# The last image's dispatch work in another order: copies ahead of statistics, maxima behind the last sums, the experts' first turn ahead of the row maxima

## The chip, the cores and the metric

One Trainium2 chip, all 8 of its cores. Each core runs the same program on 8 of the 64 images; the cores exchange nothing. The metric is the device time of the slowest core in microseconds, median of 3 runs. Everything is f32. Engines are named as in the profile: PE (TensorE), DVE (VectorE), ACT (ScalarE), POOL (GpSimd), SP (the DMA queue of SyncE).

## The reference, cut to what matters

A small vision tower: patches to 196 tokens of width 192, a test-time-training layer, a mixture of 4 experts, a causal attention with sinks, and at the end a soft mixture of experts with 64 experts of 16 slots each (1,024 slots). The change touches only the passage from the attention of the last image into the soft mixture:

```python
logits = jnp.einsum('bmd,npd->bmnp', x, phi_n)
D = jax.nn.softmax(logits, axis=1)                           # over the tokens: fills the slots
C = jax.nn.softmax(logits.reshape(bsz, m, n * p), axis=-1)   # over all slots: mixes them back
Xs = jnp.einsum('bmd,bmnp->bnpd', x, D)
hdn = _layernorm(Xs, ln_g[:, None, :], ln_b[:, None, :])
hdn = gelu(jnp.einsum('bnpd,ndh->bnph', hdn, w1) + b1[:, None, :])
Ys = jnp.einsum('bnph,nhd->bnpd', hdn, w2) + b2[:, None, :]
Y = jnp.einsum('bsd,bms->bmd', Ys.reshape(bsz, n * p, d), C)
```

## The kernel before, in words

The kernel is written engine by engine. Every engine has one stream of instructions in an order set by hand, and semaphores join the streams; an engine whose next instruction waits holds everything that stands behind it. The token stages come first, then attention and dispatch of one image after another (a body per image), then a tail that finishes image 7 (n = 7), then the experts in 16 steps of 4.

The tail is where the change lies. It takes the 1,024 slots of image 7 in four quarters q = 0 to 3 of 256 slots. Per quarter:

- PE `logits` (L1553) writes logits with slots on partitions; DVE `col_peaks` (L1902) takes their maximum; ACT `d_exp` copies the logits into `mix_weights` and takes the exponential of them (L1734, L1737).
- PE `turn_weights` (L1569) turns these to tokens on partitions; DVE `d_weights_out` (L1921) copies them from PSUM to SBUF, into one of two buffers.
- PE `slot_sums` (L1599) multiplies them with the tokens into one of two PSUM banks (0 and 1). It waits for `d_weights_out` of its quarter, and for `slot_norm` of the quarter two before, whose bank it takes.
- DVE `slot_stats` (L1931 to L1940, 8 small instructions), POOL `slot_root` (L1355, L1369) and ACT `slot_norm` (L1747) normalise the slots. SP stores the quarter to DRAM (L1341). Once quarter 0 is stored, SP loads the slot rows x of expert steps 0 and 1 (L2113) back from DRAM; once quarter 3 has been issued, those of steps 2 and 3.

Besides, the softmax over all slots needs a maximum for each token: DVE `tokens_max` (L1910, for q = 1, 2, 3, then L1914 into `max_all`), PE `turn_max` (L1578), DVE `rows_max` (L1964, and L1968 into `diag_max`), PE `spread_max` (L1585), DVE `less_row_max` (L1976), ACT `mix_exp` (L1755). The weights so made are first needed much later, when the experts' outputs are mixed; the first one to wait for `less_row_max` is PE ahead of the second output of expert step 0, because it takes the PSUM bank (7) that `spread_max` wrote.

An expert step k: PE `turn(k)` (L2228 to L2232) turns x(k) into PSUM banks 2 and 3; DVE `take_xT(k)` (L2376, L2380) copies it out with gain and shift; PE `hidden(k)` (L2250, L2256) is the first layer, into banks 4, 5, 0, 1; ACT takes the gelu (L2358); PE `output(k)` (L2281) is the second layer; DVE copies it (L2398). `turn(k + 1)` waits for `take_xT(k)`, and stands ahead of `hidden(k)` on PE. So the stream of PE runs turn(0), turn(1), hidden(0), turn(2), hidden(1), output(0), and so on. `hidden(0)` also waits for `slot_norm` of quarters 2 and 3, whose banks it takes. SP loads weights and x four steps ahead, each when PE has done with the buffer; the weights of step 4 are issued when `hidden(0)` is done. From step 6 on, mixes (L2290) stand between the outputs.

Of the kernel before, what the change touches and what calls it, by code (L numbers as in the profile page):

```python
# [17 lines left out]
IMAGES = ALL_IMAGES // CORES  # L18
# [86 lines left out]

Image = namedtuple("Image", "n b turn")
AttentionPool = namedtuple("AttentionPool", "body root")
AttentionTensor = namedtuple("AttentionTensor", "body tail fold_shift turn_x project_v project_qk turn_qk turn_last_qk scores turn_scores values")
AttentionScalar = namedtuple("AttentionScalar", "body tail xnT_out v_out qkT_out weights_exp weightsT_out y_raw_out sink_exp")
AttentionVector = namedtuple("AttentionVector", "body tail fold_shift layernorm normalise rotate_terms rotate_sums qkT_half qkT_last peaks weightsT_last sink_shift")  # L110
Attention = namedtuple("Attention", "load clear clear_rows prepare prepare_squares prepare_roots sync gpsimd tensor scalar vector "
                       "all_attended slots_taken slots_stored rows_taken")
Experts = namedtuple("Experts", "sync gpsimd tensor scalar vector")
# [12 lines left out]
def token_stages(nc, a, H, ident, ps, attention, slots_dram, attention_memory, late, out):  # L126
# [153 lines left out]
    experts = experts_combine_stage(nc, late, a, H, ps, ident, mix_weights, slots_dram, weights, attention, out)  # L280
# [115 lines left out]
    def _(pe):  # L396
# [237 lines left out]
        for m in range(1, IMAGES):  # L634
            att.body(m)
        att.tail()
        experts.tensor(pe)

    @block.scalar
    def _(act):  # L640
# [122 lines left out]
    def _(dve):  # L763
# [272 lines left out]
        for m in range(1, IMAGES):  # L1036
            att.body(m)
        att.tail()
        experts.vector(dve)

    block_ctx.close()

# [8 lines left out]
QUARTERS = 4  # L1051
# [4 lines left out]
def attention_dispatch_stage(nc, ctx, a, H, ident, ps):  # L1056
# [328 lines left out]
    def tensor(pe):  # L1385
# [187 lines left out]
        def turn_max(n):  # L1573

            pe.wait_ge(max_all_done, n + 1)
            pe.wait_ge(d_exp_done, n * 4 + (1 if n == IMAGES - 1 else 3))
            for t in range(TT):
                mm = nc.tensor.transpose(ps[0:TP, TURN, t * 128:(t + 1) * 128], max_all[:, t * TP:(t + 1) * TP], ident[:])  # L1578
            mm.then_inc(turn_psum, 1)

        def spread_max(n):

            pe.wait_ge(diag_done, n + 1)
            for t in range(TT):
# [57 lines left out]
        def tail():  # L1642

            n = IMAGES - 1
            turn_back(n)
            spread_max(n - 1)
            slot_sums(n - 1, 2)
            turn_y(n)
            project(n)
            slot_sums(n - 1, 3)  # L1650
            d_turn_x(n)
            for q in range(QUARTERS - 1):
                logits(n, q)
            turn_weights(n, 0)
            logits(n, 3)
            turn_weights(n, 1)
            slot_sums(n, 0)
            turn_weights(n, 2)
            slot_sums(n, 1)
            turn_weights(n, 3)  # L1660
            slot_sums(n, 2)
            turn_max(n)
            slot_sums(n, 3)
            spread_max(n)

        return AttentionTensor(body, tail, fold_shift, turn_x, project_v, project_qk, turn_qk, turn_last_qk, scores, turn_scores, values)

    def scalar(act, mix_weights):

# [133 lines left out]
    def vector(dve, mix_weights):  # L1803
# [138 lines left out]
        def layernorm(n, own):  # L1942

            layernorm_dve(nc, dve, own, H, n, stats, mv, veps, veps_done)
# [77 lines left out]
        def tail():  # L2022

            n = IMAGES - 1
            attended(n, Steps(dve, att_steps, n * ATT_STEPS))
            less_row_max(n - 1)
            slot_stats(n - 1, 2)
            add_residual(n)
            d_layernorm(n, Steps(dve, d_front_steps, n * FRONT_STEPS))
            d_normalise(n)  # L2030
            slot_stats(n - 1, 3)
            for q in range(QUARTERS - 1):
                col_peaks(n, q)
            d_weights_out(n, 0)
            col_peaks(n, 3)
            slot_stats(n, 0)
            d_weights_out(n, 1)
            d_weights_out(n, 2)
            slot_stats(n, 1)
            tokens_max(n, 1)  # L2040
            d_weights_out(n, 3)
            slot_stats(n, 2)
            tokens_max(n, 2)
            tokens_max(n, 3)
            rows_max(n)
            slot_stats(n, 3)
            less_row_max(n)

        return AttentionVector(body, tail, fold_shift, lambda n: layernorm(n, Steps(dve, front_steps, n * FRONT_STEPS)), normalise,
                               rotate_terms, rotate_sums, qkT_half, qkT_last, peaks, weightsT_last, sink_shift)  # L2050

    return Attention(load=load, clear=clear, clear_rows=clear_rows, prepare=prepare, prepare_squares=prepare_squares, prepare_roots=prepare_roots,
# [71 lines left out]
def experts_combine_stage(nc, ctx, a, H, ps, ident, mix_weights, slots_dram, weights, attention, out):  # L2124
# [92 lines left out]
            pool.wait_ge(scaled, n + 1)  # L2217
            nc.gpsimd.tensor_tensor(acc[:, n, 1, 0:D], acc[:, n, 1, 0:D], H[:, n, D:2 * D], ALU.add).then_inc(res_done[1], 1)

    def tensor(pe):  # L2220

        def turn(k):

# [82 lines left out]
            mix(n, n, (ST - 2,), True, False)  # L2306

        turn(0)
        for k in range(STEPS_E):
            if k + 1 < STEPS_E:  # L2310
                turn(k + 1)
            hidden(k)
            for at in mixes_at(k, 0):
                mix_round(at)
            if k > 0:
                output(k - 1, 0)
            for at in mixes_at(k, 1):
                mix_round(at)
            if k > 0:
                output(k - 1, 1)  # L2320
# [43 lines left out]
            act.wait_ge(rden_done, n + 1)  # L2364
            nc.scalar.activation(acc[:, n, 1, 0:D], acc[:, n, 1, 0:D], ACT.Copy, scale=rden[:, n, 1:2]).then_inc(scaled, 1)

    def vector(dve):

        def take_xT(k):

# [68 lines left out]

        dve.wait_ge(vectors_in, 16)  # L2440
        take_xT(0)
        for k in range(STEPS_E):
            if k == 1:
                attention.slots_stored(dve)
                for b in range(Y_BUFS):
                    nc.vector.memset(y_tile[b][:, :, D:], 1.0)
            if k + 1 < STEPS_E:
                take_xT(k + 1)
            for at in mixes_at(k, 0):
                add_mix(at)  # L2450
# [154 lines left out]
```

## Time and profile before

| what | us |
| --- | --- |
| median of 3 runs (765.22 to 782.31) | 767.01 |
| the profiled execution | 768.91 |
| its span on the slowest core, core 0 | 766.7 |
| spans of the other cores | 757.4 to 763.5 |
| PE busy, share of the span | 90% |
| DVE, ACT, POOL busy | 59%, 41%, 23% |
| `turn_max` of image 7 starts on core 0 | 552.93 |
| `hidden(0)` starts on core 0 | 563.01 |

The span runs from the first to the last instruction of core 0; what lies around it, 768.91 - 766.7 = 2.2 us, is launch and end. In a timeline row stand the start, the time from the first start to the last end of the merged instructions, engine, line, operation, tiles, their number, and in brackets how long the engine had been idle and what ended that.

### The profile page before, as it was taken

Reading aid. Unit: us, or ns where it says so; the run is one execution under the profiler, and the core shown is the slowest. Engines: PE = TensorE matmul, PEld = TensorE weight load, DVE = VectorE, ACT = ScalarE, POOL = GpSimd, SP = SyncE. Lnnn points to the kernel's source line nnn. Section 1 sums busy time; section 2 is a strip of 40 time slices with the busy share of each in tenths; the row PEclk is TensorE's granted clock in tenths of the full one; section 3 lists DMA queues with packets and bytes.
Section 4 is the critical chain, followed back from the end, with each engine's and each line's share of the span. In section 5 each row is a group of like instructions: output and inputs, shape, how many; then the busy total and the mean of one; then the engine's idle time right before and its main releaser. Section 6 shows DMA issues by size and latency. Waiting matters only on the chain.

```text
span 766.7 us, 13595 instructions; the slowest of 8 cores (757.4 to 766.7 us)
## 1 busy us (share of the span) xinstructions
PE 693.3 (90%) x5160; PEld 608.2 (79%) x5160; DVE 454.2 (59%) x1416; ACT 311.8 (41%) x854; POOL 173.0 (23%) x174
## 2 busy tenths in 40 slices
PE   4579999999988989999999999997789989999995
PEld 3358888888877867888878888776779979999995
DVE  5347656766665355888888888867543323433326
ACT  1133333334321533666667566575333322232311
POOL 2352574345412000111211111011100111001112
PEclk9778999999979877999999999999879999999999
DMA  9200000000000054000101010010756999999522
GB/s 199 63 1 12 12 0 11 12 1 1 1 1 0 1 166 154 2 37 8 42 1 44 1 43 12 32 43 1 236 174 154 269 278 315 295 279 279 112 62 63
DMA packets 44858, 65.50 MB, mean 85 GB/s; under 512 B 2641, under 2 KB 35191, under 8 KB 44504
## 3 DMA queue, kind: packets, MB, share of 16 engines
q1 hardware_dynamic: 35210, 58.19, 26.5%
q10 hardware_dynamic: 9584, 6.45, 4.2%
q8 instruction: 41, 0.67, 0.4%
q14 instruction: 23, 0.19, 0.1%
HBM read 50.84 MB, written 7.50 MB: 76 GB/s over the span
## 4 chain that ended last, share of the span: by engine, by line
PE 61%; DVE 21%; POOL 6%; ACT 4%; DMA 4%; issue 3%; SPq 0%; POOLq 0%; DVEq 0%; ACTq 0%
PE psum L2281 7%; PE psum L2250 5%; PE psum L2290 5%; PE psum L1553 5%; PE psum L1599 4%; PE psum L1409 4%; PE psum L440 3%; PE psum L527 3%; PE psum L2256 3%; DMA expw_x<-slots 3%; PE psum L541 3%; PE psum L1479 2%; PE psum L1466 2%; ACT ad_weights L1700 2%; POOL tm_zrstd L332 2%
## 5 line engine op out<-in xcount | busy, mean ns | idle before, releaser
L2358 ACT ACTIVATE exp_hid<-psum,expw_vectors 128x128 f32<-128x128 f32 x192 | 51.4, 399 | 113.3 <-PE psum L2256 113.3
L1700 ACT ACTIVATE ad_weights<-psum,ad_npk 98x98 f32<-98x98 f32 x192 | 56.2, 397 | 30.3 <-DVE ad_npk L1846 30.2
L1355 POOL TENSOR_TENSOR ad_s_rstd<-ad_s_veps,ad_mhalf 128x2 f32<-128x2 f32 x32 | 22.8, 712 | 180.7 <-DVE ad_s_veps L1940 180.7
L2214 POOL TENSOR_TENSOR exp_y_tile<-exp_y_tile,exp_b 128x768 f32<-128x768 f32 x14 | 23.2, 1677 | 155.1 <-DMA exp_y_tile<-exp_y 155.1
L527 PE MATMUL psum<-tm_m_xnT,tm_moe 97*96 97x196 f32 (+1 forms) x256 | 56.8, 377 | 0.0
L2398 DVE COPY exp_y<-psum 128x384 f32<-128x384 f32 x32 | 17.9, 558 | 60.6 <-PE psum L2281 60.6
L1553 PE MATMUL psum<-ad_d_xnT,ad_phi 96*128 96x196 f32 x256 | 51.0, 345 | 0.6 <-ACT ad_d_xnT L1727 0.6
L1599 PE MATMUL psum<-ad_d_xn,ad_d_weights 98*128 98x193 f32 x256 | 49.9, 338 | 1.6 <-DVE ad_d_weights L1921 1.6
L527 PEld LDWEIGHTS psum<-tm_m_xnT,tm_moe 97*96 97x96 f32 (+1 forms) x256 | 47.2, 190 | 3.2 <-issue 0.3
L541 PE MATMUL psum<-tm_moe,tm_hidT 97*98 97x192 f32 (+1 forms) x256 | 47.3, 326 | 1.1 <-DVE tm_logits L882 1.1
L332 POOL TENSOR_TENSOR tm_zrstd<-tm_zvar,tm_mhalf 98x24 f32<-98x24 f32 x8 | 33.3, 4163 | 64.6 <-DVE tm_zvar L777 64.6
L1599 PEld LDWEIGHTS psum<-ad_d_xn,ad_d_weights 98*128 98x128 f32 x256 | 42.7, 194 | 5.4 <-issue 2.3
L2290 PE MATMUL psum<-exp_y_tile,mix_weights 128*98 128x193 f32 x256 | 46.3, 330 | 0.7 <-DVE exp_acc L2415 0.7
L2281 PE MATMUL psum<-expw_w,exp_hid 128*128 128x192 f32 x264 | 46.1, 328 | 0.0
L1553 PEld LDWEIGHTS psum<-ad_d_xnT,ad_phi 96*128 96x128 f32 x256 | 43.2, 196 | 2.1 <-ACT ad_d_xnT L1727 0.8
L541 PEld LDWEIGHTS psum<-tm_moe,tm_hidT 97*98 97x98 f32 (+1 forms) x256 | 41.3, 164 | 4.3 <-issue 4.1
L2281 PEld LDWEIGHTS psum<-expw_w,exp_hid 128*128 128x128 f32 x264 | 43.2, 190 | 0.5
L2290 PEld LDWEIGHTS psum<-exp_y_tile,mix_weights 128*98 128x98 f32 x256 | 41.0, 165 | 2.3 <-issue 1.0
L440 PE MATMUL psum<-tm_w_in,tm_xnT 96*98 96x384 f32 (+3 forms) x128 | 38.8, 452 | 2.1 <-DVEq L976 2.1
L1843 DVE TENSOR_REDUCE ad_peak<-psum 98x9 f32<-98x882 f32 x32 | 34.4, 1075 | 8.6 <-PE psum L1470 8.6
L1747 ACT ACTIVATE ad_slot_in<-psum,ad_s_shift,ad_s_rstd 128x192 f32<-128x192 f32 x64 | 29.7, 526 | 23.4 <-POOL ad_s_shift L1369 23.4
L2250 PE MATMUL psum<-exp_xT_a,expw_w 128*128 128x128 f32 x288 | 37.7, 292 | 0.7 <-ACT exp_hid L2358 0.7
(247 smaller groups left out, 1493.9 us busy)
## 6 DMA issues: line engine op xcount, KB each, us to landing
expw_w<-in_soft_w SPq DMA_DIRECT2D x23, 1152.0 KB, 14.4
exp_w<-in_soft_w SPq DMA_DIRECT2D x9, 1152.0 KB, 13.0
expw_x<-slots SPq DMA_DIRECT2D x16, 384.0 KB, 11.8
exp_y_tile<-exp_y ACTq DMA_DIRECT2D x64, 96.0 KB, 8.2
slots<-ad_slot_in SPq DMA_DIRECT2D x7, 768.0 KB, 3.3
tm_xp<-in_patches SPq DMA_DIRECT2D x8, 196.0 KB, 2.4
out<-exp_acc SPq DMA_DIRECT2D x8, 147.0 KB
tm_moe<-in_moe SPq DMA_DIRECT2D x1, 1155.0 KB
```

The costliest lines, as they stand in the source:

```text
L332: nc.gpsimd.tensor_tensor(out[:], x[:], mhalf[:, 0:x.shape[1]], ALU.pow).then_inc(done, 1)
L440: mm = nc.tensor.matmul(o, xnT[f.b][0:K, c, t * TP:(t + 1) * TP], w_in[0:K, c, lo:hi], start=c == 0, stop=c == 1)
L527: mm = nc.tensor.matmul(HB[e % 2][0:DP, o * TOKENS:(o + 1) * TOKENS], w_1[0:K, c, e, o * DP:(o + 1) * DP], m_xnT[0:K, c], start=c == 0, st ...
L541: mm = nc.tensor.matmul(YB[0:TP, t * D:(t + 1) * D], hidT[e][0:K, c, t * TP:(t + 1) * TP], w_2[0:K, c, e], start=c == 0, stop=c == 1)
L1553: mm = nc.tensor.matmul(ps[0:128, cols_bank(n, q), s * TOKENS:(s + 1) * TOKENS], phi[:, c, (2 * q + s) * 128:(2 * q + s + 1) * 128], d_xnT ...
L1599: mm = nc.tensor.matmul(ps[0:128, sums_bank(n, q), s * (D + 1):(s + 1) * (D + 1)], d_weights[q % 2][:, t, s * 128:(s + 1) * 128], d_xn[n % ...
L1700: ins = nc.scalar.activation(weights[:, j, columns], ps[0:TP, j, columns], ACT.Exp, bias=npk[:, h, t:t + 1])
L1843: nc.vector.tensor_reduce(peak[:, group, 2:2 + CAUSAL // TP], ps[0:TP, 0:GH, 0:CAUSAL].rearrange("p h (b k) -> p h b k", k=TP), AX_X, ALU. ...
L2250: nc.tensor.matmul(out_at(m, e), w_1[k % W1_BUFS][:, e, m * 128:(m + 1) * 128], xT_a[k % 2][:, e], start=m == 0, stop=False, skip_group_ch ...
L2281: mm = nc.tensor.matmul(ps[0:ROWS, bank, parity * D:(parity + 1) * D], hid[k % 2][:, m, e], w_2[k % W2_BUFS][:, e, m], start=m == 0, stop= ...
L2290: mm = nc.tensor.matmul(ps[0:TP, bank, t * (D + 1):(t + 1) * (D + 1)], mix_weights[:, n, tile, tokens], y_tile[tile % Y_BUFS][:, n], start ...
L2358: ins = nc.scalar.activation(hid[k % 2][:, m, e], ps[0:128, HIDS[e], m * ROWS:(m + 1) * ROWS], ACT.Gelu, bias=b_1[:, k * GE + e, m:m + 1])
```

## The change

Three engines' orders are changed for the last image only; no instruction is added or taken away.

- PE: `turn_max` goes behind the last `slot_sums`, and `spread_max` goes behind the experts' `turn(0)`.
- DVE: `d_weights_out(1)` goes ahead of `slot_stats(0)`; `tokens_max(1)`, which stood between the statistics of quarter 1 and the copy of quarter 3, goes behind `slot_stats(2)`, together with the other two; `slot_stats(3)` goes ahead of `rows_max`; `less_row_max` goes behind the experts' `take_xT(0)`.
- ACT, POOL and SP keep their orders.

```diff
@@ tensor, experts
-        experts.tensor(pe)
+        experts.tensor(pe, att.spread_max)
@@ vector, experts
-        experts.vector(dve)
+        experts.vector(dve, att.less_row_max)
@@ PE tail
             slot_sums(n, 1)
             turn_weights(n, 3)
             slot_sums(n, 2)
+            slot_sums(n, 3)
             turn_max(n)
-            slot_sums(n, 3)
-            spread_max(n)
@@ DVE tail
                 col_peaks(n, q)
             d_weights_out(n, 0)
             col_peaks(n, 3)
+            d_weights_out(n, 1)
             slot_stats(n, 0)
-            d_weights_out(n, 1)
             d_weights_out(n, 2)
             slot_stats(n, 1)
-            tokens_max(n, 1)
             d_weights_out(n, 3)
             slot_stats(n, 2)
-            tokens_max(n, 2)
-            tokens_max(n, 3)
+            for q in range(1, QUARTERS):
+                tokens_max(n, q)
+            slot_stats(n, 3)
             rows_max(n)
-            slot_stats(n, 3)
-            less_row_max(n)
@@ PE experts
         turn(0)
+        spread_max()
         for k in range(STEPS_E):
             if k + 1 < STEPS_E:
                 turn(k + 1)
@@ DVE experts
         take_xT(0)
+        less_row_max()
         for k in range(STEPS_E):
```

## Rows read from the trace of the kernel before

**Rows 1.** The page, part 1: busy us, share, instructions of each engine
```profile
PE 693.3 (90%) x5160; PEld 608.2 (79%) x5160; DVE 454.2 (59%) x1416; ACT 311.8 (41%) x854; POOL 173.0 (23%) x174
```

**Rows 2.** Timeline of PE, core 0, the same stretch
```profile
546.12 1.58 PE L1599 MATMUL psum<-ad_d_xn,ad_d_weights 98*128 98x193 f32 x8 [1.56 <-DVE ad_d_weights L1921]
...
547.98 1.48 PE L1599 MATMUL psum<-ad_d_xn,ad_d_weights 98*128 98x193 f32 x8
552.93 0.67 PE L1578 MATMUL psum<-ident,ad_max_all 128*98 128x128 f32 x2 [3.48 <-DVE ad_max_all L1914]
553.39 2.78 PE L1599 MATMUL psum<-ad_d_xn,ad_d_weights 98*128 98x193 f32 x8
555.97 1.01 PE L1585 MATMUL psum<-ad_diag_max,ad_ones 98*128 98x98 f32 x4
556.77 1.06 PE L2228 MATMUL psum<-ident,expw_x 128*128 128x128 f32 x4
...
561.28 1.09 PE L2228 MATMUL psum<-ident,expw_x 128*128 128x128 f32 x4 [2.59 <-DVE exp_xT_b L2380]
...
563.01 4.46 PE L2250 MATMUL psum<-exp_xT_a,expw_w 128*128 128x128 f32 x24
...
568.95 0.66 PE L2228 MATMUL psum<-ident,expw_x 128*128 128x128 f32 x4
```

**Rows 3.** Timeline of DVE, core 0, tail and first expert step
```profile
542.41 0.57 DVE L1902 TENSOR_REDUCE ad_col_peak<-psum 128x2 f32<-128x392 f32 x1 [0.60 <-PE psum L1553]
544.16 0.63 DVE L1931 BATCH_NORM_STATS2 ad_s_stats<-psum 128x6 f32<-128x192 f32 x2 [1.19 <-PE psum L1599]
...
545.39 1.28 DVE L1921 COPY ad_d_weights<-psum 98x512 f32<-98x512 f32 x2
547.74 0.63 DVE L1931 BATCH_NORM_STATS2 ad_s_stats<-psum 128x6 f32<-128x192 f32 x2 [1.07 <-PE psum L1599]
...
551.25 1.23 DVE L1910 TENSOR_TENSOR ad_max_pair<-ad_max_pair,mix_weights 128x392 f32<-128x392 f32 x2
552.52 0.36 DVE L1914 TENSOR_TENSOR ad_max_all<-ad_max_pair 128x196 f32<-128x196 f32 x1
553.64 0.42 DVE L1964 TENSOR_REDUCE ad_row_max<-psum 98x2 f32<-98x256 f32 x1 [0.76 <-PE psum L1578]
554.10 0.45 DVE L1968 TENSOR_SCALAR ad_diag_max<-ident,ad_row_max 98x98 f32<-98x98 f32 x2
...
557.44 1.78 DVE L1976 TENSOR_TENSOR mix_weights<-mix_weights,psum 128x1568 f32<-128x1568 f32 x1
559.14 1.36 DVE L2376 TENSOR_SCALAR exp_xT_a<-psum,expw_vectors 128x128 f32<-128x128 f32 x4
```

**Rows 4.** Line L2113 (loads of x), core 0, window 540 to 556: issues, landing
```profile
L2113 SPq DMA_DIRECT2D expw_x<-slots x2: 385/446/508, 549.8 to 550.2; - x2
...
DMA to landing us min/median/max: 3.4/3.8/4.2
```

**Rows 5.** Windows, core 0: stretch, us, busy of engines, PEclk (1.00 is 2.4 GHz)
```profile
540.00:552.00 12.00, 7.89 (x52) 7.19 (x50) 8.19 (x33) 5.13 (x13) 2.62 (x5) 1.00 0.75 230
...
553.00:566.00 13.00, 10.41 (x44) 9.87 (x45) 7.80 (x28) 2.90 (x5) 0.89 (x2) 0.50 0.47 142
566.00:567.00 1.00, 1.00 (x9) 1.00 (x9) 0.00 (x0) 0.00 (x0) 0.00 (x0) 0.80 0.93 369
```

**Rows 6.** Timeline of ACT, core 0: slot_norm of quarter 0
```profile
546.55 0.91 ACT L1747 ACTIVATE ad_slot_in<-psum,ad_s_shift,ad_s_rstd 128x192 f32<-128x192 f32 x2 [2.41 <-POOL ad_s_shift L1369]
```

**Rows 7.** Timeline of PE, core 3: its turn_max
```profile
549.92 0.66 PE L1578 MATMUL psum<-ident,ad_max_all 128*98 128x128 f32 x2 [3.49 <-DVE ad_max_all L1914]
```

**Rows 8.** Line L2113 (loads of x), core 3, window 540 to 556
```profile
L2113 SPq DMA_DIRECT2D expw_x<-slots x2: 385/446/506, 548.4 to 548.8; - x2
...
DMA to landing us min/median/max: 4.0/4.6/5.1
```

**Rows 9.** Timeline of PE, core 0: turn(6) of the experts
```profile
619.68 0.66 PE L2228 MATMUL psum<-ident,expw_x 128*128 128x128 f32 x4 [3.36 <-DMA expw_x<-slots]
```

More of the change, by code:

```diff
@@ L107 @@
 AttentionPool = namedtuple("AttentionPool", "body root")
-AttentionTensor = namedtuple("AttentionTensor", "body tail fold_shift turn_x project_v project_qk turn_qk turn_last_qk scores turn_scores values")
+AttentionTensor = namedtuple("AttentionTensor", "body tail spread_max fold_shift turn_x project_v project_qk turn_qk turn_last_qk scores turn_scores values")
 AttentionScalar = namedtuple("AttentionScalar", "body tail xnT_out v_out qkT_out weights_exp weightsT_out y_raw_out sink_exp")
-AttentionVector = namedtuple("AttentionVector", "body tail fold_shift layernorm normalise rotate_terms rotate_sums qkT_half qkT_last peaks weightsT_last sink_shift")
+AttentionVector = namedtuple("AttentionVector", "body tail less_row_max fold_shift layernorm normalise rotate_terms rotate_sums qkT_half qkT_last peaks weightsT_last sink_shift")
 Attention = namedtuple("Attention", "load clear clear_rows prepare prepare_squares prepare_roots sync gpsimd tensor scalar vector "
@@ L1661, in tail @@
             slot_sums(n, 2)
+            slot_sums(n, 3)
             turn_max(n)
-            slot_sums(n, 3)
-            spread_max(n)
-        return AttentionTensor(body, tail, fold_shift, turn_x, project_v, project_qk, turn_qk, turn_last_qk, scores, turn_scores, values)
+        return AttentionTensor(body, tail, lambda: spread_max(IMAGES - 1), fold_shift, turn_x, project_v, project_qk, turn_qk, turn_last_qk, scores, turn_scores, values)
     def scalar(act, mix_weights):
@@ L2035, in tail @@
             col_peaks(n, 3)
+            d_weights_out(n, 1)
             slot_stats(n, 0)
-            d_weights_out(n, 1)
             d_weights_out(n, 2)
             slot_stats(n, 1)
-            tokens_max(n, 1)
             d_weights_out(n, 3)
             slot_stats(n, 2)
-            tokens_max(n, 2)
-            tokens_max(n, 3)
+            for q in range(1, QUARTERS):
+                tokens_max(n, q)
+            slot_stats(n, 3)
             rows_max(n)
-            slot_stats(n, 3)
-            less_row_max(n)
-        return AttentionVector(body, tail, fold_shift, lambda n: layernorm(n, Steps(dve, front_steps, n * FRONT_STEPS)), normalise,
+        return AttentionVector(body, tail, lambda: less_row_max(IMAGES - 1), fold_shift, lambda n: layernorm(n, Steps(dve, front_steps, n * FRONT_STEPS)), normalise,
                                rotate_terms, rotate_sums, qkT_half, qkT_last, peaks, weightsT_last, sink_shift)
@@ L2218, in gpsimd, with tensor @@
             nc.gpsimd.tensor_tensor(acc[:, n, 1, 0:D], acc[:, n, 1, 0:D], H[:, n, D:2 * D], ALU.add).then_inc(res_done[1], 1)
-    def tensor(pe):
+    def tensor(pe, spread_max):
         def turn(k):
@@ L2365, in scalar, with vector @@
             nc.scalar.activation(acc[:, n, 1, 0:D], acc[:, n, 1, 0:D], ACT.Copy, scale=rden[:, n, 1:2]).then_inc(scaled, 1)
-    def vector(dve):
+    def vector(dve, less_row_max):
         def take_xT(k):
```

## The prediction

> **What bounds the kernel.** I read the page first: PE is busy for 90% of the span of core 0, no other engine for more than 59% [rows 1]. So PE bounds the kernel on the whole, but a share over the whole span says nothing of the tail. The timeline of that stretch, engine by engine, is what counts. PE has work of only 1.5 us per piece there and waits for DVE between the pieces. The reader is to see two things in it. First, after the sums of quarter 2 (547.98 + 1.48 = 549.46) PE has nothing for 3.48 us, until `max_all` is there at 552.9 [rows 2], although `slot_sums(3)`, which stands behind `turn_max`, could go earlier: the bank it takes is free about 3.3 us after `slot_stats(1)` begins (547.46 - 544.16 for quarter 0, worked out below), so at 547.74 + 3.3 = 551.0 [rows 3]. Second, `turn(0)` stands behind `spread_max`, and DVE's `take_xT(0)` behind `slot_stats(3)` and `less_row_max`, so the experts begin only when all maxima are done (559.14 [rows 3]), while x(0) had landed at 549.8 + 3.4 = 553.2 [rows 4]. Behind `turn(1)` and `hidden(0)` PE runs nearly without a gap to the end, and SP's loads hang on its progress. Whatever moves the end of `hidden(0)` moves the end of the kernel, as long as no DMA takes it back.
>
> The third view is the clock. The granted clock is 1.00 (2.4 GHz) from 540 to 552 and 0.50 (1.2 GHz) from 553 to 566 [rows 5]. It fell at the end of the 3.48 us of idle PE. That makes the same eight sums take 2.78 us at 553.39 against 1.48 us at 547.98, and four transposes 1.09 against 0.66 at 568.95 [rows 2].
>
> **The change, part by part.** Nothing is added or removed, so the sum is a new timeline, made from durations of the old one. All times are of core 0.
>
> Copies ahead of statistics. `d_weights_out(1)` can start when `col_peaks(3)` ends (542.41 + 0.57 = 542.98 [rows 3]) and takes 1.28 / 2 = 0.64 us: done at 543.6, ahead of 544.16, when the sums of quarter 0 let `slot_stats(0)` begin. So it costs nothing; the idle 1.19 us of DVE ahead of 544.16 hides it, and without that cover it would push the statistics by 0.64. `slot_sums(1)` then needs no 1.56 us of waiting at 546.12 [rows 2] and runs at about 544.5 to 546.0. But `slot_sums(2)` needs `slot_norm(0)`, which is not earlier: it ends at 546.55 + 0.91 = 547.46 [rows 6]. It starts at 547.55 instead of 547.98 and ends at 549.05. So most of this part's gain dies at that bank: of 1.6 us some 0.4 is left. What is late next is ACT's chain from `slot_stats(0)`.
>
> Statistics 2, maxima, statistics 3. With `slot_sums(2)` done at 549.05, `slot_stats(2)` runs 549.1 to 550.3 (1.23 us, the distance from 544.16 to 545.39 [rows 3]). Three `tokens_max` at 0.62 (1.23 / 2) and `max_all` at 0.36 end at about 552.5 [rows 3], 0.4 ahead of before. DVE had one `tokens_max` done early in before, in time that now stands idle; that is a price of 0.6 of the new order, and it is in this sum. Meanwhile PE has run `slot_sums(3)` from about 549.6 to 551.1 (it waits for `slot_norm(1)`, which by the 3.3 us above follows statistics begun at 546.1, 1.6 earlier than the 547.74 of [rows 3]). So `slot_stats(3)` follows `max_all` with no wait: 552.5 to 553.75. `rows_max` and `diag_max` take 554.55 - 553.64 = 0.91 [rows 3] and end at 554.65. `turn_max` ran at 552.6, beside the statistics.
>
> The experts' first turn. `turn(0)` starts when x(0) has landed, 553.2 [rows 4], behind `turn_max`. The low-clock turn lasts 563.01 - 561.28 = 1.73 us [rows 2]; at full clock, by the ratio 0.66 / 1.09 of its transposes, 1.05. It ends at 554.3 or 554.95. `take_xT(0)` begins at the later of that and 554.65, so at 554.7 or 555.0; before, it began at 559.14. It takes 561.28 - 559.14 = 2.1 us up to the start of `turn(1)` [rows 2, 3], so `turn(1)` starts at 556.8 or 557.1, and `hidden(0)` at 557.9 (full clock) or 558.8 (low clock). For the low case the turn is partly spared if the clock falls late, so I take 558.5. Before: 563.01 [rows 2]. `spread_max` goes between the turns, 0.7 to 1.01 us [rows 2], in time in which PE waits for `take_xT(0)`. `less_row_max`, 1.78 us [rows 3], follows `take_xT(0)` on DVE: what stands behind it is `take_xT(1)`, done at about 556.8 + 1.8 + 2.1 = 560.7, needed by `turn(2)` only after `hidden(0)`, not before 562. Its cover is `hidden(0)`; gone, it would cost up to 1.8. `mix_exp` on ACT then ends near 560.2, ahead of the first gelu.
>
> The DMA queue. SP's own order is unchanged. The store of quarter 3 and the loads of x(2), x(3) are freed by `slot_norm(3)`, some 3.7 us earlier (statistics at 552.5 in place of 557.44 - 1.23 = 556.2 [rows 3]), and nothing of theirs is nearer to its use than before. The weights of step 4 move with `hidden(0)`.
>
> **The clock, the one uncertain term.** In the new order the longest idle stretch of PE is about 1.5 us, but there are three of them between 551 and 557, with 2 to 3 us of work among them. One gap of 1.56 us at 544.6 left the clock at 1.00, one of 3.48 brought it to 0.50, and it came back only 3.4 us into the solid run of `hidden(0)` [rows 2, 5]. `hidden(0)` lasted 568.95 - 563.01 = 5.9 us, of which 3.4 at the low clock; by the ratio of the sums (2.78 / 1.48 = 1.88) it is 4.3 at full clock throughout and 8.1 if all of it is low. I take the mixed case, 5.9 again, since the work of 551 to 557 is thin. Then the end of `hidden(0)` moves as its start: 563.01 - 558.5 = **4.5 us earlier**. Bounds: all low 563.01 - 558.8 - 2.2 = 2.0, all full 5.1 + 1.6 = 6.7.
>
> The Trainium skill ("TensorE: Matmul & The Clock Gate", "Why this matters for your kernels") says that the clock drops back to half rate after a long enough gap between bursts of matmuls, and advises to avoid such gaps. The 3.48 us gap agrees with it, and read strictly, with that gap gone, the rule gives the full clock throughout. By it the time would be 760.3; by my reading it is 762.5.
>
> **The sum.** 768.91 (the profiled execution; span 766.7 and 2.2 around it) - 4.5 = 764.4. The median of the runs shown is 1.9 below the profiled one (767.01), so 762.5 as a median. That is 0.6%; about 2% is what a measurement of this kernel can tell from no change.
>
> **Rivals.**
> (a) Forecast, 762.5, own range 761 to 765. Chance 0.50.
> (b) The clock stays at 2.4 GHz: 767.0 - 6.7 = 760.3. For it: the 3.48 us gap is gone. Against it: the thin work from 551 to 557. 0.17.
> (c) x(0) becomes the late one. On core 3 it landed at 548.4 + 4.0 = 552.4, 2.5 us after its `turn_max` at 549.92, against 0.3 us on core 0 [rows 4, 7, 8]. With core 3's distance, `turn(0)` would start at 552.6 + 2.9 = 555.5, end at 557.2 (low clock) and `take_xT(0)` begin 2.2 us later than in the forecast: gain 2.3, 764.7. Against it: the slowest core reaches its tail last, when the others' traffic is over. 0.15.
> (d) The wait for x(6) goes away. On core 0 PE waits 3.36 us at 619.68 [rows 9] for a load queued behind weights; if the new timing spares the slowest core that, up to 3.4 more: 759.1. 0.06.
> (e) Slower: that same wait grows. Nothing slackens the loads, which all hang on PE's progress, but they share the memory with the other cores' loads. One more wait of 3.36 on the slowest core leaves a gain of 1.1, two more make it slower by 2.2: 769.2. It decides from 4.5 us of added waiting on. 0.06.
> (f) It does nothing: the experts' loads, not PE, set the pace of steps 2 to 6, and the earlier start ends in a longer wait at x(6): 767. Against it: the loads of step 4 are issued at the end of `hidden(0)` and so start earlier as well. 0.06.
>
> From (a) to (c) and most of (d): 758 to 767, leaving out (e), half of (f) and the far side of (d). More than 2% is 15.3 us; no single case reaches it. Faster 0.01, same 0.97, slower 0.02.
>
> **What the profile would show.** Core 0: `slot_sums(3)` starts near 549.6 with no 3.48 us gap ahead of it, and `turn_max` behind it near 552.6. `slot_sums(2)` still waits for `slot_norm(0)`. `turn(0)` near 553.2 with its wait ended by the load of x, `take_xT(0)` near 555, `hidden(0)` near 558.5, all counted from the same `col_peaks(3)` at 542.4. PEclk 0.50 somewhere in 553 to 562. `hidden(0)` ends near 564.5 and the rest of the span has the old length, about 198 us. I am wrong if the distance from `col_peaks(3)` to `hidden(0)` shrinks by less than 3 us, or if it shrinks and the length behind `hidden(0)` grows by as much.

## The result, and the profile after

The changed kernel takes 763.5 us (median of 9 runs, 761.63 to 787.79), the kernel before beside it on the same chip 766.42 (9 runs). Two of the nine runs fell into a slower state of the chip that comes with either kernel, and the ratio leaves them out. It is 0.9967, 95% interval 0.9957 to 0.9976: 2.5 us faster (1.8 to 3.3). 762.5 was forecast, with 4.5 us to be gained. So the sign and the place were right, and the size was nearly twice what came.

The profiled execution of the changed kernel took 763.0 us, its slowest core, again core 0, 760.8. First its timeline of PE in the tail, beside [rows 2]:

```profile
541.67 1.48 PE L1599 MATMUL psum<-ad_d_xn,ad_d_weights 98*128 98x193 f32 x8
...
543.42 1.48 PE L1599 MATMUL psum<-ad_d_xn,ad_d_weights 98*128 98x193 f32 x8
...
546.63 1.55 PE L1599 MATMUL psum<-ad_d_xn,ad_d_weights 98*128 98x193 f32 x8 [1.29 <-ACT ad_slot_in L1746]
548.45 2.42 PE L1599 MATMUL psum<-ad_d_xn,ad_d_weights 98*128 98x193 f32 x8 [0.27 <-ACT ad_slot_in L1746]
551.79 0.66 PE L1578 MATMUL psum<-ident,ad_max_all 128*98 128x128 f32 x2 [0.93 <-DVE ad_max_all L1913]
553.15 1.12 PE L2225 MATMUL psum<-ident,expw_x 128*128 128x128 f32 x4 [0.69 <-DMA expw_x<-slots]
...
557.38 1.08 PE L2225 MATMUL psum<-ident,expw_x 128*128 128x128 f32 x4 [1.46 <-DVE exp_xT_b L2378]
...
559.11 4.51 PE L2247 MATMUL psum<-exp_xT_a,expw_w 128*128 128x128 f32 x24
...
565.10 0.66 PE L2225 MATMUL psum<-ident,expw_x 128*128 128x128 f32 x4
```

The gap of 3.48 us is gone, and the sums of quarter 3 follow those of quarter 2. But the first turn (L2225) now has a wait that [rows 2] does not show: for the load of x. The same in DVE's timeline, beside [rows 3]:

```profile
541.43 0.57 DVE L1901 TENSOR_REDUCE ad_col_peak<-psum 128x2 f32<-128x392 f32 x1 [0.60 <-PE psum L1553]
541.91 0.68 DVE L1920 COPY ad_d_weights<-psum 98x512 f32<-98x512 f32 x1
543.18 0.63 DVE L1930 BATCH_NORM_STATS2 ad_s_stats<-psum 128x6 f32<-128x192 f32 x2 [0.59 <-PE psum L1599]
...
551.38 0.36 DVE L1913 TENSOR_TENSOR ad_max_all<-ad_max_pair 128x196 f32<-128x196 f32 x1
...
553.33 0.45 DVE L1967 TENSOR_SCALAR ad_diag_max<-ident,ad_row_max 98x98 f32<-98x98 f32 x2
555.23 1.37 DVE L2374 TENSOR_SCALAR exp_xT_a<-psum,expw_vectors 128x128 f32<-128x128 f32 x4 [1.45 <-PE psum L2229]
```

DVE has all its maxima done at 553.78 and then idles 1.45 us for the turn. The load and the clock on core 0, beside [rows 4] and [rows 5] (windows: stretch, its us, busy of PE, PE's weight loads, DVE, ACT, POOL, PEclk, DMA share, GB/s):

```profile
L2110 SPq DMA_DIRECT2D expw_x<-slots x2: 386/447/508, 548.9 to 549.3; - x2
...
DMA to landing us min/median/max: 4.2/4.6/5.0
```

```profile
545.00:549.00 4.00, 2.43 (x15) 1.95 (x13) 2.59 (x14) 1.83 (x4) 1.35 (x4) 1.00 0.65 234
549.00:550.00 1.00, 1.00 (x5) 1.00 (x4) 0.96 (x6) 0.00 (x0) 0.40 (x1) 0.50 0.00 0
550.00:562.00 12.00, 8.92 (x39) 7.63 (x39) 9.21 (x31) 3.34 (x5) 1.73 (x4) 0.50 0.75 201
562.00:563.00 1.00, 1.00 (x8) 1.00 (x8) 0.00 (x0) 0.00 (x0) 0.00 (x0) 0.69 0.92 372
```

x(0) lands at 548.9 + 4.2 = 553.1, and the turn starts then. On this core the clock is at 1.2 GHz from 549 to past 562, as long as before, only earlier. The eight cores of this one execution differ there. The clock fell on all of them, but on core 3 it was back at 2.4 GHz before 553:

```profile
546.00:552.00 6.00, 5.55 (x21) 4.88 (x22) 5.08 (x24) 1.29 (x3) 2.12 (x4) 0.50 0.66 197
...
553.00:560.00 7.00, 6.07 (x64) 5.83 (x64) 4.47 (x14) 2.87 (x3) 0.00 (x0) 1.00 0.85 270
```

There `hidden(0)` to `turn(2)` took 4.3 us; over the cores it was 4.3 to 6.0.

The cores reach the tail at different times (`col_peaks(3)` at 537 to 543), so I count everything below from the start of `col_peaks(3)` of each core, and take the median of the eight cores of a profiled execution. "Rest" is the span behind the start of `turn(2)`, which marks the end of `hidden(0)`. One caution on the column turn(2): e10_weights_last and e13_x_ahead have the same orders up to that place, and their medians are 22.2 and 20.8, because the clock came back early on five cores of the second and on four of the first. A difference below some 1.5 us between two such rows shows nothing by itself, unless the granted clock was 1.00 in both.

| kernel | x(0) lands | take_xT(0) | hidden(0) | turn(2) | rest | ratio to before |
| --- | --- | --- | --- | --- | --- | --- |
| before | 11.3 | 16.7 | 20.6 | 26.6 | 193.8 | |
| changed | 11.4 | 13.5 | 17.4 | 23.2 | 194.0 | 0.9967 (0.9957 to 0.9976) |
| e1_turn_first | 10.8 | 14.9 | 18.1 | 23.9 | 194.6 | 0.9983 (0.9971 to 0.9995) |
| e2_sums_first | 11.7 | 15.8 | 19.7 | 24.7 | 193.8 | 0.9994 (0.9983 to 1.0006) |
| e3_copies_first | 11.9 | 16.6 | 20.4 | 26.7 | 194.5 | 0.9995 (0.9984 to 1.0005) |
| e8_idle_max | 11.7 | 13.8 | 17.7 | 23.5 | 194.2 | 0.9965 (0.9949 to 0.9981) |
| e11_old_weights_last | 10.6 | 16.6 | 20.5 | 26.6 | 193.4 | 1.0000 (0.9986 to 1.0014) |
| e10_weights_last | 10.5 | 12.8 | 16.6 | 22.2 | 193.4 | 0.9926 (0.9914 to 0.9939) |
| e6_busy | 10.6 | 13.6 | 17.3 | 21.6 | 195.5 | 0.9948 (0.9932 to 0.9964) |
| e7_all | 10.5 | 14.4 | 18.1 | 22.5 | 193.6 | 0.9949 (0.9934 to 0.9963) |
| e12_weights_last_busy | 10.5 | 12.3 | 15.3 | 19.6 | 195.1 | 0.9923 (0.9901 to 0.9944) |
| e13_x_ahead | 10.6 | 12.8 | 16.0 | 20.8 | 192.8 | 0.9920 (0.9902 to 0.9939) |
| e14_x_ahead_busy | 10.8 | 12.3 | 15.3 | 19.6 | 192.5 | 0.9876 (0.9857 to 0.9896) |

The changed kernel gains 3.3 us at turn(2), and the rest is as long as before: nothing is given back behind it on the median core. The slowest of eight cores, which the metric takes, gains 2.9 us at turn(2) in the two profiles (26.5 to 23.7), in line with the 2.5 measured. The profiled spans themselves (766.7 and 760.8) differ by more, because core 0 also reached the tail 1.0 us earlier and its rest was 2.1 us shorter; neither stands in a step of the change, and the median rest did not move.

### The profile page after: what moved, and what is told of

Read it like the earlier page. It is cut to its first block, busy times and chain, and to the rows that moved or that the text cites. A ratio compares the mean times of both kernels' runs of the same rounds, so it can differ in the third digit from the quotient of the medians.

```text
span 760.8 us, 13595 instructions; the slowest of 8 cores (751.9 to 760.8 us)
## 1 busy us (share of the span) xinstructions
PE 690.4 (91%) x5160; PEld 603.7 (79%) x5160; DVE 454.1 (60%) x1416; ACT 311.9 (41%) x854; POOL 172.9 (23%) x174
## 3 DMA queue, kind: packets, MB, share of 16 engines
q1 hardware_dynamic: 35210, 58.19, 26.7%
## 4 chain that ended last, share of the span: by engine, by line
PE 64%; DVE 19%; DMA 5%; POOL 4%; ACT 4%; issue 3%; SPq 0%; POOLq 0%; DVEq 0%; ACTq 0%
PE psum L2278 7%; PE psum L2247 5%; PE psum L2287 5%; PE psum L1553 5%; PE psum L440 5%; PE psum L1409 4%; PE psum L527 4%; PE psum L1599 4%; DMA expw_x<-slots 3%; PE psum L541 3%; PE psum L2253 3%; PE psum L1479 2%; PE psum L1466 2%; ACT ad_weights L1699 2%; PE psum L91 2%
## 5 line engine op out<-in xcount | busy, mean ns | idle before, releaser
L2211 POOL TENSOR_TENSOR exp_y_tile<-exp_y_tile,exp_b 128x768 f32<-128x768 f32 x14 | 23.2, 1680 | 153.7 <-DMA exp_y_tile<-exp_y 153.7
L527 PE MATMUL psum<-tm_m_xnT,tm_moe 97*96 97x196 f32 (+1 forms) x256 | 54.2, 365 | 0.0
L527 PEld LDWEIGHTS psum<-tm_m_xnT,tm_moe 97*96 97x96 f32 (+1 forms) x256 | 45.3, 182 | 2.7 <-issue 0.3
L440 PE MATMUL psum<-tm_w_in,tm_xnT 96*98 96x384 f32 (+3 forms) x128 | 43.1, 492 | 2.1 <-DVEq L976 2.1
L1409 PE MATMUL psum<-ad_w_in,ad_xnT 96*98 96x192 f32 (+3 forms) x128 | 38.1, 432 | 0.0
## 6 DMA issues: line engine op xcount, KB each, us to landing
expw_x<-slots SPq DMA_DIRECT2D x16, 384.0 KB, 12.9
```

Of the source, the lines that this page charges most:

```text
L440: mm = nc.tensor.matmul(o, xnT[f.b][0:K, c, t * TP:(t + 1) * TP], w_in[0:K, c, lo:hi], start=c == 0, stop=c == 1)
L527: mm = nc.tensor.matmul(HB[e % 2][0:DP, o * TOKENS:(o + 1) * TOKENS], w_1[0:K, c, e, o * DP:(o + 1) * DP], m_xnT[0:K, c], start=c == 0, st ...
L1409: mm = nc.tensor.matmul(o, xnT[0:K, c, t * TP:(t + 1) * TP], w_in[0:K, c, lo:hi], start=c == 0, stop=c == 1)
```

## The experiments

**The parts one by one.** Three runs take one part each on the kernel before.

The experts' first turn alone:

```diff
 PE tail:
-            spread_max(n)
 PE experts:
         turn(0)
+        spread_max()
 DVE tail:
-            less_row_max(n)
 DVE experts:
         take_xT(0)
+        less_row_max()
```

> The kernel before with one part of the change alone: turn(0) ahead of spread_max and take_xT(0) ahead of less_row_max. All distances count from the start of col_peaks(3), median over the 8 cores. In before take_xT(0) begins at 16.7, hidden(0) at 20.6 and turn(2), which is the end of hidden(0), at 26.6; in the changed kernel at 13.5, 17.4 and 23.2. Theory A (the parts add up along one chain): take_xT(0) follows slot_stats(3), which the late slot_sums(3) still holds until about 15.0, so take_xT(0) at 15.4, hidden(0) at 19.3, gain 1.2 us, about 0.9985 in the ratio to before. Theory B (the experts' turn is the whole change, the orders ahead of it do nothing): hidden(0) near 17.4, gain 3. Theory C (the gain is all in the orders ahead of it): hidden(0) at 20.6.

hidden(0) came at 18.1, a gain of 2.5 us, and the ratio is 0.9983. That is between theories A and B. take_xT(0) was near A's number (14.9 for 15.4). The rest of the surplus is the clock: on core 1 it was back at 2.4 GHz from 554 to 557, in time for turn(1), and low again in hidden(0):

```profile
550.00:553.00 3.00, 3.00 (x14) 2.91 (x13) 1.32 (x5) 0.43 (x2) 0.00 (x0) 0.56 0.77 219
...
554.00:557.00 3.00, 1.16 (x11) 1.02 (x10) 2.83 (x7) 0.91 (x2) 0.83 (x2) 1.00 0.10 34
557.00:561.00 4.00, 4.00 (x24) 4.00 (x23) 2.85 (x11) 1.51 (x1) 0.00 (x0) 0.57 0.80 159
```

In the time 1.3 us arrived, of 2.7 at turn(2): the rest grew by 0.8 on the median core, and seven of the eight cores waited 1.5 to 3.4 us for one x in the expert steps (in before five, 0.3 to 3.4), which comes up again below.

The sums of quarter 3 and their statistics ahead of the row maxima:

```diff
 PE tail:
             slot_sums(n, 2)
+            slot_sums(n, 3)
             turn_max(n)
-            slot_sums(n, 3)
             spread_max(n)
 DVE tail:
+            slot_stats(n, 3)
             rows_max(n)
-            slot_stats(n, 3)
             less_row_max(n)
```

> The kernel before with another part alone: slot_sums(3) ahead of turn_max on PE and slot_stats(3) ahead of rows_max on DVE; copies, tokens_max and the experts' turn stay. Theory A: the sums run at 8.9, so statistics 3 follow max_all without a wait, but rows_max waits for them; take_xT(0) still stands behind all the maxima, near 15.4, hidden(0) at 19.0 to 19.4, gain 1.2 to 1.6 us. Theory B: no change of hidden(0), 20.6. Theory C: gain near 3.

hidden(0) at 19.7, a gain of 0.9; turn(2) gained 1.8, because hidden(0) took 4.8 to 5.1 us instead of 5.9 on five of the cores. In the times it is not to be told from nothing.

The copies, with `tokens_max(1)` behind the statistics of quarter 2:

```diff
+            d_weights_out(n, 1)
             slot_stats(n, 0)
-            d_weights_out(n, 1)
             d_weights_out(n, 2)
             slot_stats(n, 1)
-            tokens_max(n, 1)
             d_weights_out(n, 3)
             slot_stats(n, 2)
+            tokens_max(n, 1)
             tokens_max(n, 2)
```

> The kernel before with only DVE's first reorder: d_weights_out(1) ahead of slot_stats(0), and tokens_max(1) behind slot_stats(2). Theory A: slot_sums(2) stays held by slot_norm(0), max_all comes 0.2 us earlier (10.3 for 10.5), and since turn_max still leads slot_sums(3) hidden(0) comes at 20.4: a gain of 0.2 us, not to be told from 1.000 in the times. Theory C would have it give 1 us or more.

0.2 us at hidden(0), nothing at turn(2) or in the ratio, as expected: alone it has no way to the end. The three parts give 2.5 + 0.9 + 0.2 = 3.6 at hidden(0), all together 3.2. The experts' turn is the larger part of the change (1.3 of the 2.5 us in the time, the other two not told from nothing), and when the other parts are added, x(0) stops them.

**What stops the changed kernel: x(0).** In its profile PE waits for x(0) ahead of turn(0) on five of the eight cores, for 0.2 to 2.1 us; on the other three turn(0) comes right behind `turn_max`. Core 6 waits longest:

```profile
550.25 0.42 PE L1578 MATMUL psum<-ident,ad_max_all 128*98 128x128 f32 x2 [1.81 <-DVE ad_max_all L1913]
552.74 1.12 PE L2225 MATMUL psum<-ident,expw_x 128*128 128x128 f32 x4 [2.06 <-DMA expw_x<-slots]
```

One run makes DVE earlier, others the load.

```diff
             d_weights_out(n, 3)
+            tokens_max(n, 1)
             slot_stats(n, 2)
-            for q in range(1, QUARTERS):
+            for q in range(2, QUARTERS):
                 tokens_max(n, q)
```

> The changed kernel with tokens_max(1) put back ahead of slot_stats(2), into the 1.3 us in which DVE waits for slot_sums(2). max_all comes 0.6 us earlier (9.7 from col_peaks(3) instead of 10.3), slot_stats(3) and the maxima too. Theory D (the first turn waits for x(0), median landing 11.4, and not for DVE): turn(0), take_xT(0) and hidden(0) stay where they are, 17.4, and the time does not change. Rival I (DVE's chain of maxima is what ends last, as the blind sum had it): hidden(0) at 16.8, 0.6 us faster.

The time did not change (0.9965), as theory D has it. But not all of it went as written: `max_all` did come at 9.6 instead of 10.3, yet the last maxima ended at 12.9 instead of 12.35. The chain begins on POOL (core 4, first the timeline of POOL, then PE):

```profile
543.59 0.70 POOL L1355 TENSOR_TENSOR ad_s_rstd<-ad_s_veps,ad_mhalf 128x2 f32<-128x2 f32 x1 [9.78 <-DVE ad_s_veps L1939]
...
545.41 1.55 POOL L1355 TENSOR_TENSOR ad_s_rstd<-ad_s_veps,ad_mhalf 128x2 f32<-128x2 f32 x1 [0.84 <-DVE ad_s_veps L1939]
```

```profile
548.32 2.91 PE L1599 MATMUL psum<-ad_d_xn,ad_d_weights 98*128 98x193 f32 x8 [1.12 <-ACT ad_slot_in L1746]
```

The same power takes 1.55 us instead of 0.70 where a `tokens_max` of DVE falls into it, so `slot_norm(1)` is late, and the sums of quarter 3 wait 1.12 us for it. At the low clock they then take 2.91 us, and `slot_stats(3)` waits for them. So DVE's chain ended 0.6 us later, not earlier, and the time, whose interval is wider than that, does not decide by itself against rival I. The profile does: take_xT(0) began at 13.8 by the median, 0.9 us behind the last maxima. The "price of 0.6" that the prediction's sum saw in DVE's idle time was not there to be had.

The load, first with SP's two late weight loads behind x(0) and x(1):

```diff
-        load_late_weights()
         for q in range(QUARTERS):
...
                 load_first_x((0, 1))
+                load_late_weights()
```

> The changed kernel with SP's late weight loads (w_2 of step 2, w_1 of step 3) moved behind the loads of x(0) and x(1). In the changed kernel turn(0) starts the moment x(0) lands, at 11.4 from col_peaks(3) by the median of the cores (10.4 to 12.8). Theory D (x(0) has become what the experts wait for, and it is late because the weights' traffic is ahead of it): x(0) lands before 10.5, turn(0) follows turn_max at about 10.9, take_xT(0) begins at 12.4 to 12.8 instead of 13.5, and hidden(0) at 16.3 to 16.7: 0.8 to 1.1 us faster than the changed kernel. Rival E (the landing is the load's own latency behind the store): x(0) lands as before, near 11.4, and no time changes. The two weight loads land later; if that reaches steps 2 or 3, the wait shows there and eats the gain.

x(0) landed at 10.8 by the median and hidden(0) came at 16.6, as theory D says. But turn(2) came at 25.0, 1.8 later than in the changed kernel, since x(2) is now behind the weights (timeline of PE, core 1):

```profile
567.74 0.88 PE L2225 MATMUL psum<-ident,expw_x 128*128 128x128 f32 x4 [3.65 <-DMA expw_x<-slots]
```

Two runs of it count, with 765.4 us each, too few for a ratio; both are slower than the changed kernel's median. The wait had only moved. With the weights behind x(3):

```diff
-        load_late_weights()
         for q in range(QUARTERS):
...
         load_first_x((2, 3))
+        load_late_weights()
```

> The changed kernel with the late weight loads (w_2 of step 2, w_1 of step 3) issued behind the loads of x(2) and x(3), not only behind x(0) and x(1). In the run with them behind x(0) and x(1) hidden(0) began 0.8 us earlier than in the changed kernel (16.6 for 17.4 from col_peaks(3)), but turn(2) started only at 25.0 (changed kernel 23.2), so x(2) had become late. Theory D (x(0) is what the first turn waits for): hidden(0) again near 16.6 and now turn(2) near 22.4 to 22.8, 0.6 to 0.8 us ahead of the changed kernel, with the rest of the span as long as before. Rival F: w_1 of step 3 or w_2 of step 2, now some 20 us later, are late themselves, and the rest of the span grows by more than the gain.

hidden(0) at 16.6 and turn(2) at 22.2, as written; neither of the two weights was late. The ratio is 0.9926, 3.1 us better than the changed kernel, of which 1.0 shows at turn(2). In the mean over the timed runs the median core gained 1.2 us over the changed kernel (755.2 for 756.4), the slowest core 2.7 (758.2 for 760.8). So the surplus is on the slowest core. The latest x(0) came at 12.8 in the changed kernel and at 11.8 here, which would be 1 us of it. For the other part the profiles have a candidate, PE's wait for one x in the expert steps. In the changed kernel cores 0, 2, 5 and 6 waited 1.7 to 2.9 us for it, and these are the four with the longest spans (core 6: us in total, times, longest); here one core waited 2.8, one 1.6 and the others at most 0.6. It is one execution of each, so the share is not measured.

```profile
PE psum L2225 <- DMA expw_x<-slots: 2.8, 1, 2.8
```

The landings also show what the edit does for x(0). SP issues it when the store of quarter 0 has landed. That store went out at 5.1 on every core; x(0) followed at 7.0 to 8.1 in the changed kernel and at 7.0 on every core here. From its own issue it took 3.4 to 4.9 us there and 3.3 to 4.8 here. So the weights had held back the store ahead of it, more than the load itself. The same edit on the kernel before:

> The kernel before, with only SP's order changed: the late weight loads (w_2 of step 2, w_1 of step 3) behind the loads of x(2) and x(3). On the changed kernel this edit gave 0.9926 in place of 0.9967, 3.1 us, of which only 1.0 us shows at turn(2). Theory D (the first turn of the changed kernel waits for x(0), that of the kernel before does not): here turn(0), hidden(0) and turn(2) stay at 14.3, 20.6 and 26.6, and the ratio is 1.000; then the 2 us beyond turn(2) on the changed kernel belong to the new order too. Rival J (the order of the loads helps the expert steps by itself, through shorter waits for x in the steps 5 and 6): turn(2) stays, and the ratio is still 0.997 or less, with a shorter rest of the span than the median 193.8 and less than the 3.4 us of waiting on the worst core.

Nothing, 1.0000. Where turn(0) comes at 14.3, a load that lands at 11.3 or 10.6 is hidden. Rival J falls for the time of this kernel, and the three runs together show that it is the change that brought x(0) onto the path.

**The clock.** 37 matmuls that do nothing, in the waits from `slot_sums(2)` to `turn(1)`, hold PE busy (`keep_busy(8)`, `(12)`, `(5)` and `(12)`):

```diff
+        def keep_busy(times):
+            for _ in range(times):
+                nc.tensor.matmul(ps[0:128, LAST_COLS[3], 0:128], ident[:], ident[:], start=True, stop=True)
...
+            keep_busy(8)
             slot_sums(n, 2)
             slot_sums(n, 3)
+            keep_busy(12)
             turn_max(n)
+            keep_busy(5)
 PE experts:
         spread_max()
+        keep_busy(12)
```

> The changed kernel with 37 matmuls of the identity by itself added on PE in its waiting time from slot_sums(2) to turn(1) (8, 12, 5 and 12 of them), into a PSUM bank that nobody reads then. It prices the clock. Theory G (the low clock in the passage costs what hidden(0) and the turns take longer): the granted clock stays 1.00 from 545 on, turn(0) takes 1.1 us instead of 1.8, turn(1) 1.0 instead of 1.7, and from hidden(0) to turn(2) 4.4 to 4.6 us instead of 5.8. hidden(0) at 16.0 from col_peaks(3), turn(2) at 20.5 instead of 23.2: 2.7 us faster than the changed kernel, ratio to before 0.993. Rival H (the end hangs on DMA in the expert steps): turn(2) is early, and the waits for x(5) or x(6) grow by what was won, so that the ratio stays at 0.997.

The clock stayed at 1.00, and hidden(0) to turn(2) took 4.3 us instead of 5.8. But the added matmuls were mis-sized: each is two instructions, 0.23 us, where I had reckoned half (core 1):

```profile
548.21 2.84 PE L1606 MATMUL psum<-ident 128*128 128x128 f32 x24
```

So turn(0) was held until 12.4 by the matmuls themselves, and turn(2) came at 21.6, a gain of 1.6, not 2.7. The ratio 0.9948 holds about that much, though the rest grew by 1.5 us on the median core: both theories in part. All three edits together:

> All three together on the changed kernel: late weights behind x(3), tokens_max(1) in DVE's idle time, and the 37 added matmuls. x(0) lands near 10.7, the maxima end at 11.8, take_xT(0) at 11.9, hidden(0) at 15.1, turn(2) at 19.6 from col_peaks(3), against 23.2 in the changed kernel and 26.6 in before. If the chain alone sets the end: 6 to 7 us faster than before, ratio 0.991. If DMA in the expert steps takes part of it back, the waits for x in the steps 5 and 6 show how much.

turn(0) at 13.3, again behind the added matmuls and the later maxima, turn(2) at 22.5: the expectation failed, and the two reasons are those just named, POOL and the 0.23 us. So the next run has fewer matmuls and leaves `tokens_max` where the change has it:

```diff
-            keep_busy(8)
+            keep_busy(5)
...
-            keep_busy(12)
+            keep_busy(5)
             turn_max(n)
-            keep_busy(5)
+            keep_busy(1)
 PE experts:
-        keep_busy(12)
+        keep_busy(6)
```

> The changed kernel with the late weights behind x(3), and fewer added matmuls (5, 5, 1 and 6; each took 0.23 us on PE in the run with 37 of them, twice what was reckoned, which put turn(0) off by 1.0 us). Theory G (the clock): the granted clock stays 1.00, turn(0) follows turn_max at 10.9, take_xT(0) stands right behind the maxima at 12.4, hidden(0) at 15.6 to 15.9 and turn(2) at 20.0 to 20.3, against 22.2 with the late weights alone: 2 us faster than that kernel, ratio to before 0.990. Rival H (what PE wins ahead of turn(2) is waited away in the steps 5 and 6 for x): turn(2) as said, and the ratio stays near 0.9926, the rest of the span longer by 1 to 2 us.

Here turn(0) follows turn_max at 10.85, take_xT(0) begins at 12.3 and turn(2) at 19.6, 2.6 us ahead of e10_weights_last (1.2 ahead of e13_x_ahead, by the caution above). And the ratio is 0.9923 for 0.9926: nothing of it can be seen in the time. The rest is 195.1 for 193.4. Rival H is right, and the waits of PE in the expert steps say where (core 2, total us, times, longest):

```profile
PE psum L2233 <- DMA expw_x<-slots: 3.4, 1, 3.4
```

**Where it went: one load of x in the expert steps.** It is the x of step 7, by counting the turns and SP's loads; [rows 9], the prediction and some of the expectations number it one or two lower. SP's queue on core 0 of the changed kernel (L2110 x, L2100 w_1, L2104 w_2), and of the run in which each x from step 5 on is issued one place earlier (core 0 too, which reached the tail 2.5 us earlier there):

```profile
585.52 0.62 SPq L2110 DMA_DIRECT2D expw_x<-slots  x1
586.19 3.09 SPq L2100 DMA_DIRECT2D expw_w<-in_soft_w  x1
594.13 0.70 SPq L2104 DMA_DIRECT2D exp_w<-in_soft_w  x1
594.88 3.33 SPq L2110 DMA_DIRECT2D expw_x<-slots  x1
```

```profile
580.11 0.54 SPq L2104 DMA_DIRECT2D expw_w<-in_soft_w  x1
580.69 2.92 SPq L2110 DMA_DIRECT2D expw_x<-slots  x1
```

In the changed kernel the x of step 7 goes out at 594.9 behind a w_1 and a w_2; it landed at 615.4, and PE had waited 2.9 us for it:

```profile
615.41 0.66 PE L2225 MATMUL psum<-ident,expw_x 128*128 128x128 f32 x4 [2.93 <-DMA expw_x<-slots]
```

With the edit below it goes out at 580.7. It still took 18.6 us to land, for 20.5; what helps is that it starts 11.7 us earlier, counted from `col_peaks(3)`.

```diff
-                sp.wait_ge(xT_psum, k - W1_BUFS + 1)
-                load_x(k)
+                for step in range(k if k == W1_BUFS else k + 1, min(k + 2, STEPS_E)):
+                    sp.wait_ge(xT_psum, step - X_BUFS + 1)
+                    load_x(step)
```

> The changed kernel with the late weights behind x(3) (0.9926 before this edit), and with SP issuing each x(k + 1) from step 5 on ahead of w_1 of step k, one place of the loop earlier, where its buffer is already free. The x that PE waits for is that of step 7: in the changed kernel it is issued at 594.9 and lands at 615.4, 20.5 us later, behind a w_1 and a w_2. Theory K (the wait is for this one load's place in the queue): it is issued near 585, the waits of PE for x (0.2 us by the median of the cores, 2.8 on the worst) go to nothing, the rest of the span is 193.4 or less on every core, and the slowest core wins 1 to 2 us: ratio 0.990 to 0.991. Rival L (the memory's rate is what is short): the wait moves to a weight load of the same steps, and the ratio stays at 0.9926.

No core waits for x any more, and the rest is 192.8. The ratio, 0.9920, is inside the interval of 0.9926: less than expected, because without the added matmuls only one core in the profile of e10_weights_last had waited long (2.8 us).

> The same edit of SP on the kernel that also has 17 added matmuls to hold the clock. There turn(2) came at 19.6 from col_peaks(3), 2.6 us earlier than without them (22.2), and the rest of the span grew from 193.4 to 195.1, so that the ratio stayed at 0.9923. Theory K: with x ahead the rest returns to 193.4 and the 2.6 us count, ratio 0.987 to 0.989. Rival L: PE waits for weights instead, the rest stays near 195, ratio 0.992. turn(2) itself should not move.

0.9876 (0.9857 to 0.9896), the range of theory K: with x ahead, what PE wins ahead of turn(2) counts. The rest is 192.5 on the median core and 192.3 to 192.6 on all, and behind turn(2) PE waits for no load on any core. Rival L falls. Against e13_x_ahead the time gained 3.4 us and the median turn(2) only 1.2, but the latest of the eight cores reached turn(2) at 20.2 instead of 23.4: the steady clock helps the core that the metric takes. This version beats both kernels, at 756.3 us; its spans:

```profile
core 0: 751.9 us, clock 0.945
...
core 2: 752.7 us, clock 0.955
...
core 7: 749.0 us, clock 0.957
```

## Why the prediction was right, and where it was not

**The copies.** Right. DVE's copy ended at 542.59, ahead of the statistics at 543.18; `slot_sums(1)` moved up against the sums of quarter 0; and `slot_sums(2)` waited 1.29 us for `slot_norm(0)`, at 5.20 from `col_peaks(3)` where the sum had 5.14. Alone, the part is worth 0.2 us.

**Statistics and maxima.** Right within 0.2 us. `slot_sums(3)` at 7.0 (sum: 7.2), `max_all` ended at 10.3 (10.1), `diag_max` at 12.35 (12.2). The sums took 2.42 us and not 1.5, since the clock had fallen earlier than assumed; they were still done at 9.4, ahead of `max_all`, so it cost nothing here.

**"turn(0) starts when x(0) has landed, 553.2."** The rule was right and the number was not: this is the term that was mis-sized. I took the landing from core 0 of before, 3.4 us behind its issue, where nothing had to wait for it. On core 0 it now took 4.2, and over the cores x(0) lands between 10.4 and 12.8 us from `col_peaks(3)`. The trace of before held that warning: its eight cores spread from 10.4 to 13.3, and core 0's 10.8 was among the early ones. Core 0's take_xT(0) began at 13.8 instead of 12.6, counted from `col_peaks(3)`. The landing gave 0.9 us of that. The other 0.3 is the turn at low clock, 2.08 us up to `take_xT(0)` where the sum had 1.73. That is rival (c), which had 0.15: it came true in part, on five of eight cores. The reason against it ("the slowest core reaches its tail last, when the others' traffic is over") failed. Core 0, the slowest and nearly the last to reach the tail, had its x(0) 0.9 us late, and core 6, the second slowest, had the latest. Rival (c)'s own sum adds 2.9 us to 552.6; its rows give 2.5, or 2.8 with `turn_max` 0.3 earlier.

**hidden(0) at 558.5.** That is 16.1 from `col_peaks(3)`; core 0 had 17.7. Besides the 1.2 us above, the discount of 0.3 for a turn at low clock "partly spared" was wrong: the clock was low through both turns. The prediction named as its sign of being wrong that this distance shrinks by less than 3 us. On core 0 it shrank by 2.9, from 20.6 to 17.7, so by its own sign it just failed there; on the median core it shrank by 3.2.

**The clock.** On core 0 it cost what was assumed: `hidden(0)` took 5.99 us up to `turn(2)`, for 5.9. That the figure fits so well is partly luck. It was carried over from before and not worked out, the fall came 7.5 us behind `col_peaks(3)`, ahead of all the gaps that the sum had in view (from 551 on, 8.6), and on the other cores the same work took 4.3 to 5.9 us. Rival (b) did not come on core 0, which sets the time; on core 3 it nearly did, with `hidden(0)` at 15.9 and turn(2) at 20.2, for the 15.5 and 19.8 that its sum gives. The clock had fallen there too, and was back in time. The Trainium skill ("TensorE: Matmul & The Clock Gate", "Why this matters for your kernels") advises against long idle gaps of PE between bursts of matmuls; read strictly, as the prediction did, it would have kept the clock with the 3.48 us gap gone. The trace does not agree: the clock fell after gaps of 1.29 and 0.27 us. The measurement decides, and the runs with PE held busy show the other side, 1.00 throughout the passage on all eight cores.

**"SP's loads hang on its progress", the reason against rival (f).** For the change itself it held on the median core: the rest was 194.0 for 193.8. As a rule it did not. In e12_weights_last_busy 1.7 us of what turn(2) won were waited away at one load, and in e1_turn_first 0.8. So rival (f) had the right mechanism, and what it had wrong is how much of this change it takes. Rival (d) barely came: core 0's wait of 3.36 us became 2.93.

**The total.** 4.5 less 1.6 on core 0 is the 2.9 that its profile shows at turn(2), and 2.5 in the times. The time itself, 763.5 for 762.5, is nearer than the gain because the kernel before also came out 0.6 us lower, 766.4, than the 767.0 that the forecast started from.

## What to carry to other kernels

Work that is moved forward arrives at the next wait, so look up when each input of the moved instruction lands on all cores, not on the one whose page you read; a load that was hidden has a spread that you have never had to pay for. When a gain at one place does not reach the end, compare the length of the span behind that place, and then the queue that feeds it: here one load stood behind two larger ones that were needed later. An instruction put into idle time of one engine can still slow another, as `tokens_max` seems to have done with POOL's power.

## What was not expected of the hardware

POOL's power of 128x2 takes 0.70 us beside DVE's copy from PSUM and 1.55 where DVE's `tokens_max` (0.55 us, a tensor_tensor with both inputs in SBUF) falls into it; in the kernel before it took 0.95 beside one. The Trainium skill ("GPSIMD Engine Reference", "1. Specifications") says that the SBUF interfaces are shared with VectorE and that DVE instructions with two SBUF inputs contend; the trace agrees in the direction, with 0.85 us more on an operation of 0.70. That is more than the 0.55 us for which `tokens_max` ran, so why it is so much stays open.

The load of x(0), 384 KB, took 3.2 to 5.4 us from issue to landing over the cores of all profiles, and that of the x of step 7, of the same size and behind two weight loads, 18.6 to 20.5 in the two looked at. The Trainium skill ("DMA: Bandwidth & Descriptors", "Queues, rings and completion order") says that each DMA engine consumes descriptors in the order of its ring; the runs are in line with it, for an earlier place in the queue alone took the waits for x away.
